# A graph network on one Trainium2 core: the destination rows of x are gathered by POOL in the attention stage, no longer in the node stage

## The chip, the cores and the metric

The kernel runs on one core of a Trainium2 chip. The metric is the device time of one execution in microseconds (us), the median of three runs. The profile comes from one more execution. Its engines are named as in the profile: PE (TensorE), DVE (VectorE), ACT (ScalarE), POOL (GpSimd) and SP (SyncE, which here issues transfers only).

## What is computed

Two graph layers with a layer norm ahead of each, over 100,000 nodes of 128 features and 25,000 edges sorted by destination:

```python
h = jnp.maximum(_layernorm(x, axis=-1), 0.0)
x = x + _L0_gnn_ref(h, edge_index, ...)   # attention: 4 heads, softmax over the edges of a destination, self loops included
h = jnp.maximum(_layernorm(x, axis=-1), 0.0)
x = x + _L1_gnn_ref(h, edge_index, ...)   # message W[type] @ h[src] summed by destination, then a GRU cell
```

The self loop makes the attention of a node without an incoming edge trivial (weight 1 on itself), so such a node needs its own row only. For an edge the kernel needs two rows of x: that of its source and that of its destination.

## The kernel before, in words

After some setup (0 to 47 us of the span) the kernel runs three stages, one after the other, with a barrier between them.

**The node stage** treats all 100,000 nodes as if no edge came in: 196 chunks of 512 nodes, each through layer norm, a matmul, a second layer norm and the GRU gates without messages, with a store to `x1_table` and one to `out`. It also prepares the next stage: `pick` on POOL (L572 to L581) gathers rows of x with indirect DMAs, 125 rows each, into the ring `nPICK` (8 buffers of four tiles), and SP stores each full buffer to a table in HBM (`store_picks`, L542). Before the change there are 400 such gathers, 2.04 for each chunk: 200 by `src_idx` into `x_src`, 200 by `dst_idx` into `x_dst`, in groups of four, sources and destinations in turn.

**The attention stage** runs over 50 chunks of 500 edges (four tiles of 125). SP loads the source rows `gXS` (ring of 4) and the destination rows `gXD` (ring of 8) in edge order from the two tables (`load_rows`, L963). DVE takes statistics (L67) and the variance (`gVE`, L888), POOL raises to the power -1/2 (`gRS`, L861, once for two chunks), DVE makes the shift (`gNB`, L896), ACT normalizes, PE transposes and multiplies, DVE and ACT do the softmax with segmented scans along the sorted edges (`attend`, L1066 to L1116), and `add_rows` (L1136) adds the destination's own row, read from `gXD`, into `gOUT`. POOL then scatters the tiles of `gOUT` to `x1_table` with four indirect DMAs for each chunk (L870).

**The message stage** runs over the same 50 chunks. There POOL gathers the source rows from `x1_table` with four indirect DMAs for each chunk (L848) and scatters the results with four (L870), beside three element operations.

The order of work on an engine is the order in which the program lists it. `skewed` (L48) writes it: in step n every entry (lag, body) runs for chunk n - lag, in the order of the entries. On POOL in the attention stage that was, in step n, `gRS` for chunk n-1 (odd chunks only) and the scatter of chunk n-9; on DVE in step n: shift of n-3, weight sums of n-7, statistics of n-1, reciprocals of n-7, variance of n-1, `attend` of n-5, `add_rows` of n-7. Engines wait for each other through semaphores alone. `x_out` counts the chunks that `add_rows` has finished, `own_landed` the arrival of `gXD`.

Of the kernel before, what the change touches and what calls it, by code (L numbers as in the profile page):

```python
# [7 lines left out]
F32 = mybir.dt.float32  # L8
# [4 lines left out]
F = 128  # L13
ROWS = 125
TILES = 4
# [32 lines left out]
def skewed(chunks, stages):  # L48


    stages = [(st[0], st[1], st[2] if len(st) > 2 else 0) for st in stages]
    last_lag = max(lag + more for lag, _, more in stages)
    for n in range(chunks + last_lag):
        for lag, body, more in stages:
            if 0 <= n - lag < chunks + more:
                body(Step(n - lag))


def fills(chunks, depth, slot):

    return (chunks - slot + depth - 1) // depth
# [9 lines left out]
def build(nc, x, src, dst, etype, W, att_src, att_dst, bias, msg_W, msg_b, w_ih, w_hh, b_ih, b_hh, out):  # L71
    N, E = x.shape[0], src.shape[0]
    NODE_CHUNKS, EDGE_CHUNKS, EDGE_TILES = -(-N // NODES), E // CHUNK, E // ROWS
# [3 lines left out]
    x1_table = nc.dram_tensor("x1_table", (N, F), F32).ap()  # L77
    x1_edges = nc.dram_tensor("x1_edges", (E, F), F32).ap()
    x_src = nc.dram_tensor("x_src", (E, F), F32).ap()
    x_dst = nc.dram_tensor("x_dst", (E, F), F32).ap()  # L80

    with ExitStack() as ctx:
        def sb(name, shape, dt=F32):
# [29 lines left out]
        src_idx = sb("src_idx", [ROWS, EDGE_TILES], U32)  # L113
# [345 lines left out]
        def chunk_rows(table, c):  # L459

            return table[bass.ds(c.n * CHUNK, CHUNK), :].rearrange("(j p) f -> p j f", p=ROWS)

        with ExitStack() as dctx:
# [46 lines left out]

                return c.n == NODE_CHUNKS - 1 and N % NODES != 0

            PICKS = 2 * EDGE_TILES

            def picks_of(c):

# [2 lines left out]
            with nc.Block() as block:  # L519
                @block.sync  # L520
                def _(sp):
                    def load(c):
                        if c.has_before(8):
                            sp.wait_ge(norm0, c.n - 7)
                            sp.wait_ge(x1, c.n - 7)
                        sp.dma_start(X[c.slot(8)][:, :, :], rows_of(x, c)).then_inc(x_landed[c.slot(8)], 16)

                    def store_x1(c):
                        sp.wait_ge(x1, c.n + 1)
                        if overlaps(c):  # L530
                            p = c.before(1)
                            sp.wait_ge(x1_stored[p.slot(8)], 16 * p.uses(8))
                        sp.dma_start(rows_of(x1_table, c), X1[c.slot(8)][:, :, :]).then_inc(x1_stored[c.slot(8)], 16)

                    def store_out(c):
                        sp.wait_ge(outsum, c.n + 1)
                        if overlaps(c):
                            p = c.before(1)
                            sp.wait_ge(out_stored[p.slot(4)], 16 * p.uses(4))
                        sp.dma_start(rows_of(out, c), OUT[c.slot(4)][:, :, :]).then_inc(out_stored[c.slot(4)], 16)  # L540

                    def store_picks(c):  # L542
                        for q in picks_of(c):
                            if q % TILES == TILES - 1:
                                g = Step(q // TILES)
                                sp.wait_ge(picked[g.slot(8)], 16 * TILES * g.uses(8))
                                sp.dma_start(chunk_rows((x_src, x_dst)[g.slot(2)], Step(g.n // 2)), PICK[g.slot(8)][:, :, :]).then_inc(pick_stored[g.slot(8)], 16)

                    skewed(NODE_CHUNKS, [(0, load), (6, store_x1), (14, store_out), (3, store_picks)])
                    for i, s in enumerate(pick_stored):  # L550
                        sp.wait_ge(s, 16 * fills(2 * EDGE_CHUNKS, 8, i))
                    for i, s in enumerate(x1_stored):
                        sp.wait_ge(s, 16 * fills(NODE_CHUNKS, 8, i))
                    for i, s in enumerate(out_stored):
                        sp.wait_ge(s, 16 * fills(NODE_CHUNKS, 4, i))

                @block.gpsimd
                def _(pool):
                    def rstds(c):

                        b = c.slot(4)
                        pool.wait_ge(ve, c.n + 1)
                        if c.has_before(4):
                            pool.wait_ge(norm0, c.n - 3)
                            pool.wait_ge(nb, c.n - 3)
                        if c.has_before(7):
                            pool.wait_ge(norm1, c.n - 6)
                            pool.wait_ge(norm1a, c.n - 6)
                        pool.tensor_tensor(RS[b][:, :, :], VE[b][:, :, :], minus_half[:, 0:2 * TILES].rearrange("p (k j) -> p k j", k=2),  # L569
                                           ALU.pow).then_inc(rstd, 1)  # L570

                    def pick(c):  # L572
                        for q in picks_of(c):
                            g = Step(q // TILES)
                            j = q % TILES
                            if j == 0 and g.has_before(8):
                                pool.wait_ge(pick_stored[g.slot(8)], 16 * (g.uses(8) - 1))
                            t = g.n // 2 * TILES + j
                            pool.indirect_dma_start(out=PICK[g.slot(8)][:, j, :], out_offset=None, in_=x,  # L579
                                                    in_offset=bass.IndirectOffsetOnAxis(ap=(src_idx, dst_idx)[g.slot(2)][:, t:t + 1], axis=0),  # L580
                                                    bounds_check=N - 1, oob_is_err=False).then_inc(picked[g.slot(8)], 16)  # L581

                    skewed(NODE_CHUNKS, [(1, rstds, 3), (0, pick)])
# [268 lines left out]
        def edge_rstd(pool, s, c):  # L852

            if c.slot(2) == 0:
                return
            p = c.slot(4) // 2
            pool.wait_ge(s.ve, c.n + 1)
            if c.has_before(4):
                pool.wait_ge(s.norm, c.n - 3)
                pool.wait_ge(s.nb, c.n - 3)  # L860
            pool.tensor_tensor(s.RS[p][:, :, :], s.VE[p][:, :, :], minus_half[0:ROWS, :].rearrange("p (k j) -> p k j", k=2),  # L861
                               ALU.pow).then_inc(s.rstd, 1)
# [8 lines left out]
                                        in_=s.OUT[b][:, j, :], in_offset=None,  # L871
                                        bounds_check=N - 1, oob_is_err=False).then_inc(s.scattered[b], 16)

        def edge_stats(dve, s, c, tiles):
            dve.wait_ge(s.gathered[c.slot(4)], 16 * tiles * c.uses(4))
            dve.wait_ge(s.own_landed[c.slot(4)], 16 * c.uses(4))
            if c.has_before(4):
                dve.wait_ge(s.nb, c.n - 3)
            for X in (s.XS, s.XD):
                for pair in range(TILES // 2):  # L880
                    i = pair_stats(dve, s.ST[c.slot(4)][:, (0 if X is s.XS else TILES):], X[c.slot(len(X))], pair)
            i.then_inc(s.bn, 1)
# [50 lines left out]
        with ExitStack() as gctx:  # L933
# [22 lines left out]
            with nc.Block() as block:  # L956
                @block.sync
                def _(sp):
                    def store_own(c):

                        sp.wait_ge(s.x_out, c.n + 1)
                        sp.dma_start(chunk_rows(x1_edges, c), s.OUT[c.slot(4)][:, :, :]).then_inc(own_stored[c.slot(4)], 16)
                    def load_rows(c):  # L963
                        b = c.slot(4)
                        if c.has_before(4):
                            sp.wait_ge(s.norm, c.n - 3)
                        sp.dma_start(s.XS[b][:, :, :], chunk_rows(x_src, c)).then_inc(s.gathered[b], 16)
                        if c.has_before(8):
                            sp.wait_ge(s.x_out, c.n - 7)
                        sp.dma_start(s.XD[c.slot(8)][:, :, :], chunk_rows(x_dst, c)).then_inc(s.own_landed[b], 16)  # L970

                    skewed(EDGE_CHUNKS, [(0, load_rows), (2, lambda c: load_keep_cut(sp, s, c, (lmm, mx, lift))), (9, store_own)])
                    for i, m in enumerate(own_stored):
                        sp.wait_ge(m, 16 * fills(EDGE_CHUNKS, 4, i))

                @block.gpsimd
                def _(pool):
                    skewed(EDGE_CHUNKS, [(1, lambda c: edge_rstd(pool, s, c)),
                                                  (9, lambda c: scatter(pool, s, c, x1_table))])
                    wait_scatters(pool, s)  # L980

# [71 lines left out]
                def _(dve):  # L1053
# [74 lines left out]
                    def add_rows(c):  # L1128
# [4 lines left out]
                        if c.has_before(4):  # L1133
# [4 lines left out]
                                          ALU.add).then_inc(s.x_out, 1)  # L1138

                    skewed(EDGE_CHUNKS, [(3, lambda c: edge_shift(dve, s, c)),  # L1140
                                                 (7, weight_sums), (1, lambda c: edge_stats(dve, s, c, 1)),
                                                 (7, reciprocals), (1, lambda c: edge_variance(dve, s, c)), (5, attend, 1), (7, add_rows)])

        end_phase()
# [205 lines left out]
```

## Time and profile before

| what | value |
|---|---|
| median of 3 runs | 2960.24 us (2957.72 to 2962.82) |
| the profiled execution, its own time | 2958.8 us |
| its span | 2957.1 us |
| node stage | about 47 to 1256 us |
| attention stage | about 1257 to 1918 us |
| message stage | about 1924 to 2957 us |
| busy over the span | PE 79%, DVE 79%, POOL 78%, ACT 61% |

The times of the stages are read from the first and the last instructions of their lines. Busy shares over the whole span mix three stages with different limits, so the prediction reads each stage by itself. In the groups of instructions an engine's wait is put down to what ended it; "issue" is time for which the profile shows no wait. For POOL such time stands between two indirect DMAs in a row.

### The profile page before, as it was taken

How to read it: one execution, taken by the hardware profiler on the slowest of the kernel's cores; microseconds unless marked ns; L12 is line 12 of the kernel's file. 1: busy time of each engine (PE TensorE's matmuls, PEld its weight loads, DVE VectorE, ACT ScalarE, POOL GpSimd, SP SyncE). 2: the span in 40 equal slices, each digit the busy share in tenths (PEclk: the TensorE clock that was granted, in tenths of full speed). 3: DMA queues.
4: the chain of work that ended last, by engine and by line, in shares of the span. 5: the costliest groups of instructions: out<-in, count | busy, mean ns of one | idle time of the engine just before them, and what ended most of it. 6: DMA issues, size and time to landing. Idle time of an engine off the chain costs nothing. (4 is left out here: it accounts for less than half of the span.)

```text
span 2957.1 us, 37707 instructions
## 1 busy us (share of the span) xinstructions
PE 2334.2 (79%) x8967; PEld 1296.3 (44%) x8967; DVE 2340.0 (79%) x4955; ACT 1801.5 (61%) x4260; POOL 2296.6 (78%) x1369
## 2 busy tenths in 40 slices
PE   3999999999999999758777777548877778777785
PEld 2555555555555555434443444224333333333342
DVE  4899999999999999869999999737455544555563
ACT  1888888888888888657777777423233322233231
POOL 3888888888888888425665666678888888888897
PEclk9999999999999999978889888669888888887887
DMA  3565555555555555344444444233333223333341
GB/s 82 162 187 173 169 178 183 171 176 174 181 176 176 177 176 176 116 115 111 118 122 122 123 123 117 64 101 92 83 90 91 81 82 83 95 92 85 83 100 35
DMA packets 381643, 372.59 MB, mean 126 GB/s; under 512 B 77622, under 2 KB 291644, under 8 KB 381424
## 3 DMA queue, kind: packets, MB, share of 16 engines
q1 hardware_dynamic: 301424, 309.90, 35.8%
q0 software_dynamic: 80000, 60.28, 8.5%
q8 instruction: 75, 1.23, 0.2%
q14 instruction: 144, 1.18, 0.1%
HBM read 206.59 MB, written 167.26 MB: 126 GB/s over the span
## 5 line engine op out<-in xcount | busy, mean ns | idle before, releaser
L780 PE MATMUL bank<-nH1T,whh_T 128*128 128x512 f32 x1176 | 537.7, 593 | 3.6 <-ACT nZ L729 3.5
L569 POOL TENSOR_TENSOR nRS<-nVE,minus_half 128x8 f32<-128x8 f32 x199 | 415.5, 2088 | 54.5 <-DVE nVE L615 48.8
L848 POOL DMA_INDIRECT mXS<-x_table,src_idx x200 | 342.2, 1711 | 80.1 <-issue 65.8
L870 POOL DMA_INDIRECT out<-mOUT,end_idx x200 | 334.6, 1673 | 55.8 <-issue 55.8
L579 POOL DMA_INDIRECT nPICK<-in_x,src_idx x200 | 305.2, 1526 | 70.3 <-issue 69.3
L870 POOL DMA_INDIRECT x_table<-gOUT,end_idx x200 | 294.1, 1471 | 69.2 <-issue 58.9
L1215 PE MATMUL bank<-mHM,msgW_sb 128*128 128x500 f32 x800 | 345.3, 585 | 0.0
L579 POOL DMA_INDIRECT nPICK<-in_x,dst_idx x200 | 305.4, 1527 | 50.5 <-issue 48.8
L694 ACT ACTIVATE nHN<-nX,nNB,nRS 128x128 f32<-128x128 f32 x784 | 320.4, 479 | 7.9 <-DVE nNB L626 7.9
L67 DVE BATCH_NORM_STATS2 nST<-nX 128x6 f32<-128x256 f32 x784 | 297.7, 422 | 9.5 <-DMA nX<-in_x 2.8
L904 ACT ACTIVATE mHN<-mXS,mNB,mRS 125x128 f32<-125x128 f32 x200 | 82.2, 484 | 349.4 <-DVE mNB L896 349.4
L780 PEld LDWEIGHTS bank<-nH1T,whh_T 128*128 128x128 f32 x1176 | 208.6, 191 | 192.1 <-issue 192.0
L896 DVE SCALAR_TENSOR_TENSOR mNB<-mST,mRS 125x8 f32<-125x8 f32 x50 | 31.6, 632 | 306.4 <-POOL mRS L861 306.4
L861 POOL TENSOR_TENSOR gRS<-gVE,minus_half 125x16 f32<-125x16 f32 x25 | 81.5, 3259 | 243.3 <-DVE gVE L888 243.3
L1281 DVE SCALAR_TENSOR_TENSOR mHM<-mTYPE,mH 128x500 f32<-128x500 int32 x400 | 242.0, 667 | 3.0 <-ACT mH L925 3.0
L1215 PEld LDWEIGHTS bank<-mHM,msgW_sb 128*128 128x128 f32 x800 | 153.0, 191 | 183.7 <-issue 178.9
L761 PE MATMUL bank<-W_sb,nHT 128*128 128x128 f32 x1568 | 230.8, 291 | 0.6 <-ACT nHT L713 0.2
L761 PEld LDWEIGHTS bank<-W_sb,nHT 128*128 128x128 f32 x1568 | 193.0, 194 | 46.1 <-issue 43.5
L914 PE MATMUL bank<-ident,mHN 125*128 125x125 f32 x400 | 72.1, 340 | 178.1 <-ACT mHN L904 178.1
L788 PE MATMUL bank<-ident,nD 128*128 128x128 f32 x784 | 124.3, 282 | 103.0 <-DVE nOUT L679 102.8
L737 ACT ACTIVATE nNN<-nNT,bih 128x512 f32<-128x512 f32 x196 | 141.5, 722 | 90.0 <-DVE nNT L652 89.9
L705 ACT ACTIVATE nH1N<-nX,nNB,nRS 128x128 f32<-128x128 f32 x392 | 169.2, 479 | 2.7 <-DVE nNB L626 2.7
(183 smaller groups left out, 5523.7 us busy)
## 6 DMA issues: line engine op xcount, KB each, us to landing
nX<-in_x SPq DMA_DIRECT2D x196, 256.0 KB
x_table<-nX SPq DMA_DIRECT2D x196, 256.0 KB, 3.4
out<-nOUT SPq DMA_DIRECT2D x196, 256.0 KB
gKC<-e_keep_cut SPq DMA_DIRECT2D x50, 500.0 KB, 6.4
mKC<-e_keep_cut SPq DMA_DIRECT2D x50, 500.0 KB, 6.6
x_src<-nPICK SPq DMA_DIRECT2D x50, 250.0 KB
x_dst<-nPICK SPq DMA_DIRECT2D x50, 250.0 KB
gXS<-x_src SPq DMA_DIRECT2D x50, 250.0 KB
```

The source lines that it names most:

```text
L67: return dve.bn_stats(ST[:, 2 * pair:2 * pair + 2, :].rearrange("p j s -> p (j s)"), X[:, 2 * pair:2 * pair + 2, :].rearrange("p j f -> p ...
L569: pool.tensor_tensor(RS[b][:, :, :], VE[b][:, :, :], minus_half[:, 0:2 * TILES].rearrange("p (k j) -> p k j", k=2), ALU.pow).then_inc(rstd, 1)
L579: pool.indirect_dma_start(out=PICK[g.slot(8)][:, j, :], out_offset=None, in_=x, in_offset=bass.IndirectOffsetOnAxis(ap=(src_idx, dst_idx)[ ...
L694: i = act.activation(HN[c.slot(2)][:, j, :], X[c.slot(8)][:, j, :], ACT.Identity, bias=NB[b][:, 0, j:j + 1], scale=RS[b][:, 0, j:j + 1])
L705: i = act.activation(H1N[c.slot(2)][:, j, :], X1[c.slot(8)][:, j, :], ACT.Identity, bias=NB[b][:, 1, j:j + 1], scale=RS[b][:, 1, j:j + 1])
L737: act.activation(NN[b][:, :], NT[b][:, :], ACT.Tanh, bias=bih[:, 2:3]).then_inc(nn, 1)
L761: i = pe.matmul(P_W[:, j * F:(j + 1) * F], HT[c.slot(2)][:, j * 128:(j + 1) * 128], W_sb[:, :], start=False, stop=(j == TILES - 1))
L780: i = pe.matmul(P[:, :], whh_T[:, g, :], H1T[c.slot(6)][:, :], start=True, stop=True)
L848: pool.indirect_dma_start(out=s.XS[b][:, j, :], out_offset=None, in_=table, in_offset=bass.IndirectOffsetOnAxis(ap=src_idx[:, t:t + 1], ax ...
L870: pool.indirect_dma_start(out=to, out_offset=bass.IndirectOffsetOnAxis(ap=end_idx[:, t:t + 1], axis=0), in_=s.OUT[b][:, j, :], in_offset=None,
L1215: pe.matmul(P_M[:, 0:CHUNK], msgW_sb[:, t, :], HM[ETYPES * c.slot(2) + t][:, :], start=(t == 0), stop=False).then_inc(msg_used, 1)
L1281: dve.scalar_tensor_tensor(HM[ETYPES * b + t][:, :], TYPE[k][:, :], float(t), s.H[c.slot(len(s.H))][:, 0, :], ALU.is_equal, ALU.mult).then ...
```

## The change

The node stage gathers source rows only: 200 gathers in place of 400 and 50 stores to HBM in place of 100. The table `x_dst` is gone. In the attention stage SP no longer loads `gXD`. In its place POOL gathers the four tiles of a chunk from x with four indirect DMAs straight into `gXD`, as the first entry of each step, for chunk n itself; before the first of them it waits until the ring's buffer is free (`x_out`). DVE's statistics wait for the four arrivals. The diff, its core:

```diff
-            PICKS = 2 * EDGE_TILES
+            PICKS = EDGE_TILES
...
-                            t = g.n // 2 * TILES + j
+                            t = g.n * TILES + j
                             pool.indirect_dma_start(out=PICK[g.slot(8)][:, j, :], out_offset=None, in_=x,
-                                                    in_offset=bass.IndirectOffsetOnAxis(ap=(src_idx, dst_idx)[g.slot(2)][:, t:t + 1], axis=0),
+                                                    in_offset=bass.IndirectOffsetOnAxis(ap=src_idx[:, t:t + 1], axis=0),
...
-        def edge_stats(dve, s, c, tiles):
+        def edge_stats(dve, s, c, tiles, own_tiles=1):
             dve.wait_ge(s.gathered[c.slot(4)], 16 * tiles * c.uses(4))
-            dve.wait_ge(s.own_landed[c.slot(4)], 16 * c.uses(4))
+            dve.wait_ge(s.own_landed[c.slot(4)], 16 * own_tiles * c.uses(4))
...
-                        if c.has_before(8):
-                            sp.wait_ge(s.x_out, c.n - 7)
-                        sp.dma_start(s.XD[c.slot(8)][:, :, :], chunk_rows(x_dst, c)).then_inc(s.own_landed[b], 16)
...
-                    skewed(EDGE_CHUNKS, [(1, lambda c: edge_rstd(pool, s, c)),
+                    def gather_own(c):
+                        if c.has_before(8):
+                            pool.wait_ge(s.x_out, c.n - 7)
+                        for j in range(TILES):
+                            t = c.n * TILES + j
+                            pool.indirect_dma_start(out=s.XD[c.slot(8)][:, j, :], out_offset=None, in_=x,
+                                                    in_offset=bass.IndirectOffsetOnAxis(ap=dst_idx[:, t:t + 1], axis=0),
+                                                    bounds_check=N - 1, oob_is_err=False).then_inc(s.own_landed[c.slot(4)], 16)
+
+                    skewed(EDGE_CHUNKS, [(0, gather_own), (1, lambda c: edge_rstd(pool, s, c)),
                                                   (9, lambda c: scatter(pool, s, c, x1_table))])
```

The line numbers of the changed kernel are one lower than those of before from the removed declaration on (L860 for L861), and a few higher behind the new function.

POOL at the start of the attention stage before, from its first instruction to the third power; x4 or x8 counts neighbours alike, and four gathers or scatters make a chunk:

```order
L861 TENSOR_TENSOR gRS<-gVE,minus_half 125x16 x4
L870 DMA x_table<-gOUT,end_idx 100000x128 x4
L861 TENSOR_TENSOR gRS<-gVE,minus_half 125x16
L870 DMA x_table<-gOUT,end_idx 100000x128 x8
L861 TENSOR_TENSOR gRS<-gVE,minus_half 125x16
```

The same place now, L979 being the new gather:

```order
L979 DMA gXD<-in_x,dst_idx 125x128 x8
L860 TENSOR_TENSOR gRS<-gVE,minus_half 125x16
L979 DMA gXD<-in_x,dst_idx 125x128 x4
L869 DMA x_table<-gOUT,end_idx 100000x128 x4
L979 DMA gXD<-in_x,dst_idx 125x128 x4
L860 TENSOR_TENSOR gRS<-gVE,minus_half 125x16
L869 DMA x_table<-gOUT,end_idx 100000x128 x4
```

These rows begin behind the gathers of chunks 0 to 6 and three powers. Between two powers stand eight gathers and eight scatters now, where eight scatters stood; a power stands behind the gather of the chunk after its own.

SP in the same stage before, one step of its steady part:

```order
L962 DMA x_edges<-gOUT 125x4x128
L967 DMA gXS<-x_src 125x4x128
L970 DMA gXD<-x_dst 125x4x128
L834 DMA gKC<-e_keep_cut 128x2x500
```

And now, where one transfer of four has left the queue and the others have kept their order:

```order
L961 DMA x_edges<-gOUT 125x4x128
L966 DMA gXS<-x_src 125x4x128
L833 DMA gKC<-e_keep_cut 128x2x500
```

POOL in the node stage before, two steps of its steady part:

```order
L569 TENSOR_TENSOR nRS<-nVE,minus_half 128x8
L579 DMA nPICK<-in_x,dst_idx 125x128 x2
L569 TENSOR_TENSOR nRS<-nVE,minus_half 128x8
L579 DMA nPICK<-in_x,dst_idx 125x128
L579 DMA nPICK<-in_x,src_idx 125x128
```

And now, where one gather is left between two powers:

```order
L568 TENSOR_TENSOR nRS<-nVE,minus_half 128x8
L578 DMA nPICK<-in_x,src_idx 125x128
```

## Rows read from the trace of the kernel before

**Rows 1.** Busy time in stretches of the node and attention stages (us; x counts instructions)

```profile
core 0: us, PE busy (x) PEld busy (x) DVE busy (x) ACT busy (x) POOL busy (x), PEclk, DMA share, GB/s
...
1150.00:1200.00 50.00, 45.85 (x222) 27.38 (x220) 48.66 (x119) 43.57 (x92) 43.62 (x26) 1.00 0.56 175
...
1500.00:1700.00 200.00, 152.58 (x523) 80.69 (x521) 200.00 (x372) 150.04 (x470) 121.89 (x74) 0.88 0.48 123
```

**Rows 2.** DVE in time order at two steps of the attention stage (start, duration)

```profile
1529.91 0.68 DVE L1136 TENSOR_TENSOR gOUT<-gSCALED,gXD 125x512 f32<-125x512 f32 x1
...
1542.25 0.69 DVE L1136 TENSOR_TENSOR gOUT<-gSCALED,gXD 125x512 f32<-125x512 f32 x1
```

**Rows 3.** POOL in time order over two chunks of the attention stage

```profile
1520.01 3.29 POOL L861 TENSOR_TENSOR gRS<-gVE,minus_half 125x16 f32<-125x16 f32 x1 [6.62 <-DVE gVE L888]
...
1535.75 1.19 POOL L870 DMA_INDIRECT x_table<-gOUT,end_idx  x1 [0.30 <-issue]
1544.73 3.29 POOL L861 TENSOR_TENSOR gRS<-gVE,minus_half 125x16 f32<-125x16 f32 x1 [7.80 <-DVE gVE L888]
```

**Rows 4.** Groups of instructions: busy time and mean, then idle time before them

```profile
L848 POOL DMA_INDIRECT mXS<-x_table,src_idx x200 | 342.2, 1711 | 80.1 <-issue 65.8 <-ACT mHN L904 14.3
L870 POOL DMA_INDIRECT out<-mOUT,end_idx x200 | 334.6, 1673 | 55.8 <-issue 55.8
...
L579 POOL DMA_INDIRECT nPICK<-in_x,dst_idx x200 | 305.4, 1527 | 50.5 <-issue 48.8 <-DVE nH1N L643 0.9 <-DVE nNB L626 0.7
...
L870 POOL DMA_INDIRECT x_table<-gOUT,end_idx x200 | 294.1, 1471 | 69.2 <-issue 58.9 <-DVE gOUT L1136 10.3
...
L861 POOL TENSOR_TENSOR gRS<-gVE,minus_half 125x16 f32<-125x16 f32 x25 | 81.5, 3259 | 243.3 <-DVE gVE L888 243.3
```

**Rows 5.** POOL, the last scatter of the attention stage, with DVE at rest

```profile
1916.39 1.19 POOL L870 DMA_INDIRECT x_table<-gOUT,end_idx  x1 [0.30 <-issue]
```

**Rows 6.** POOL, a gather at the start of the message stage, with DVE at rest

```profile
1930.42 1.27 POOL L848 DMA_INDIRECT mXS<-x_table,src_idx  x1 [0.30 <-issue]
```

**Rows 7.** POOL, scatters in a row beside a saturated DVE, once round DVE's step

```profile
1857.87 2.01 POOL L870 DMA_INDIRECT x_table<-gOUT,end_idx  x1 [0.30 <-issue]
...
1869.53 2.01 POOL L870 DMA_INDIRECT x_table<-gOUT,end_idx  x1 [0.30 <-issue]
```

**Rows 8.** DVE in the message stage: eight masks with two inputs in SBUF

```profile
2308.88 4.78 DVE L1281 SCALAR_TENSOR_TENSOR mHM<-mTYPE,mH 128x500 f32<-128x500 int32 x8
```

**Rows 9.** POOL at the same time

```profile
2309.74 5.03 POOL L870 DMA_INDIRECT out<-mOUT,end_idx  x1 [0.30 <-issue]
```

**Rows 10.** DVE at the start of the attention stage: first statistics, first finished chunk

```profile
1264.30 0.76 DVE L67 BATCH_NORM_STATS2 gST<-gXS 125x6 f32<-125x256 f32 x2 [11.08 <-DMA gXD<-x_dst]
...
1319.80 0.69 DVE L1136 TENSOR_TENSOR gOUT<-gSCALED,gXD 125x512 f32<-125x512 f32 x1
```

**Rows 11.** SP at the start of the attention stage: its first transfer

```profile
1256.70 0.28 SPq L967 DMA_DIRECT2D gXS<-x_src  x1
```

**Rows 12.** The gathers of L579: time from issue to landing

```profile
DMA to landing us min/median/max: 3.4/4.5/6.8
```

**Rows 13.** DVE near the end of the node stage: starts of L652, once a step

```profile
1204.01 0.73 DVE L652 SCALAR_TENSOR_TENSOR nNT<-bank,bhh,nR 128x512 f32<-128x512 f32 x1
...
1210.01 0.73 DVE L652 SCALAR_TENSOR_TENSOR nNT<-bank,bhh,nR 128x512 f32<-128x512 f32 x1
1210.66 0.16 DVE L615 TENSOR_SCALAR nVE<-nST 128x8 f32<-128x8 f32 x1
1215.48 0.73 DVE L652 SCALAR_TENSOR_TENSOR nNT<-bank,bhh,nR 128x512 f32<-128x512 f32 x1
```

**Rows 14.** POOL at the start of the node stage: one step

```profile
60.98 1.68 POOL L569 TENSOR_TENSOR nRS<-nVE,minus_half 128x8 f32<-128x8 f32 x1
...
65.82 1.68 POOL L569 TENSOR_TENSOR nRS<-nVE,minus_half 128x8 f32<-128x8 f32 x1
```

**Rows 15.** DVE at the start of the node stage: a variance beside a gather

```profile
60.42 0.50 DVE L615 TENSOR_SCALAR nVE<-nST 128x8 f32<-128x8 f32 x1
```

More of the change, by code:

```diff
@@ L79, in build @@
     x_src = nc.dram_tensor("x_src", (E, F), F32).ap()
-    x_dst = nc.dram_tensor("x_dst", (E, F), F32).ap()
     with ExitStack() as ctx:
@@ L546, in store_picks @@
                                 sp.wait_ge(picked[g.slot(8)], 16 * TILES * g.uses(8))
-                                sp.dma_start(chunk_rows((x_src, x_dst)[g.slot(2)], Step(g.n // 2)), PICK[g.slot(8)][:, :, :]).then_inc(pick_stored[g.slot(8)], 16)
+                                sp.dma_start(chunk_rows(x_src, g), PICK[g.slot(8)][:, :, :]).then_inc(pick_stored[g.slot(8)], 16)
                     skewed(NODE_CHUNKS, [(0, load), (6, store_x1), (14, store_out), (3, store_picks)])
                     for i, s in enumerate(pick_stored):
-                        sp.wait_ge(s, 16 * fills(2 * EDGE_CHUNKS, 8, i))
+                        sp.wait_ge(s, 16 * fills(EDGE_CHUNKS, 8, i))
                     for i, s in enumerate(x1_stored):
@@ L1140, in _ @@
                     skewed(EDGE_CHUNKS, [(3, lambda c: edge_shift(dve, s, c)),
-                                                 (7, weight_sums), (1, lambda c: edge_stats(dve, s, c, 1)),
+                                                 (7, weight_sums), (1, lambda c: edge_stats(dve, s, c, 1, TILES)),
                                                  (7, reciprocals), (1, lambda c: edge_variance(dve, s, c)), (5, attend, 1), (7, add_rows)])
```

## The prediction

> **What bounds the kernel now.** I read busy time by stretches first, then each engine in order of time inside a stage, and only then the groups. In the node stage DVE is busy 48.66 of 50 us and POOL 43.62; in the steady attention stage DVE is busy all 200 of 200 us, POOL only 121.89 [rows 1]. The reader is to see that DVE sets the pace in both stages that the change touches, and that POOL has much less room than its share over the span (78%) suggests. In the attention stage `add_rows` starts at 1529.91 and at 1542.25: 12.34 us for a chunk, 24.7 for two [rows 2]. POOL's pattern repeats every two chunks: one power at 1520.01, then eight scatters, the last from 1535.75 to 1536.94, then 7.80 us of waiting for DVE's `gVE`, and the next power at 1544.73 [rows 3]. So POOL works 24.72 - 7.80 = 16.9 us of 24.7, and the room for more is 7.8 us for each pair of chunks. The whole question is whether eight more gathers fit there.
>
> **The change part by part. First, what a gather and a scatter cost POOL.** Both are indirect DMAs: POOL is busy with one and then about 0.30 us goes by before the next ("issue"). With DVE at rest a scatter takes 1.19 + 0.30 = 1.49 us [rows 5] and a gather 1.27 + 0.30 = 1.57 [rows 6], so a gather costs 0.08 more. Beside a busy DVE both get longer. Over the attention stage the 200 scatters took 294.1 us and stood idle 69.2, of which 10.3 waited for data: (294.1 + 69.2 - 10.3) / 200 = 1.765 us each [rows 4]. Eight of them last longer than one step of DVE, so they meet nearly all of its instructions and the mean is a fair sample. For a gather I add the 0.08: 1.845 us. The nearest gathers beside a busy DVE, those of the node stage by `dst_idx`, agree: (305.4 + 50.5) / 200 = 1.78 [rows 4]. The bounds: below, 1.49 and 1.57, as if DVE never disturbed POOL; above, the message stage, (334.6 + 55.8) / 200 = 1.95 for a scatter and (342.2 + 65.8) / 200 = 2.04 for a gather, its data waits left out [rows 4]. Near the upper end also stands the one place where POOL scatters without a pause beside a saturated DVE: six in the 11.66 us from 1857.87 to 1869.53, 1.94 each [rows 7]. But a DVE that has to wait for POOL is at rest a quarter of the time, and a quarter of 1.49 and three quarters of 1.94 make 1.83. I take 1.765, the row of the stage itself; both ends stay for the range.
>
> Why DVE disturbs POOL is seen best where it is largest: DVE runs eight masks with two inputs in SBUF from 2308.88 to 2313.66 [rows 8], and the scatter issued at 2309.74 takes 5.03 us, to 2314.77 [rows 9]. That is the end of the masks plus 1.1 us, about one undisturbed scatter: POOL was held until DVE let go. The attention stage has many such operations (the scans, `gUV`, `gARG`).
>
> The Trainium skill, page "SBUF — State Buffer", section "Who interferes with whom", says that a DVE instruction in a 2-port mode holds up GpSimd's descriptor writing, and that `tensor_tensor` did not in its probe, since its second input takes the read side of the shared ports only. The row of the 5.03 us scatter disagrees for these indirect DMAs. By that rule POOL would run at the undisturbed price, +46 us, which is the first rival below. The Trainium skill's page "SBUF — State Buffer" also advises, in "Summary: rules for kernel authors", to issue a DMA from the ACT or SP queue where it is to hide under a DVE operation; this change takes 50 loads the other way, from SP to POOL.
>
> **Second, the sum for the attention stage.** A pair of chunks now holds one power (3.3 us, 81.5 / 25 [rows 4]), eight scatters and eight gathers: 3.3 + 8 x 1.765 + 8 x 1.845 = 32.2 us against DVE's 24.7. It doesn't fit: 14.8 us are added into 7.8 us of room. Even undisturbed it is 3.3 + 11.9 + 12.6 = 27.8. POOL becomes the bound, at about 16.1 us a chunk.
>
> The stage doesn't start in that state, since scatters begin in step 9 only. POOL starts where SP starts now, at 1256.70 [rows 11]. It needs 4 x 1.57 = 6.3 us for a chunk's gathers, and they land 3.4 to 6.8 us after issue [rows 12], so the first four have landed at about 1256.7 + 4.7 + 4.5 = 1266, against DVE's first statistics at 1264.30 now [rows 10]. Chunks then follow every 6.3 us, with the powers of chunks 1 and 3 (3.3 us each) in the same queue: DVE's first `attend`, which needs the fifth chunk, comes some 6 us later than now. What is queued behind POOL's new wait for a free buffer are the power and the scatters. It first applies in step 8, for the end of `add_rows` of chunk 0, at 1319.80 + 0.69 = 1320.5 now [rows 10], so 1326.5. Step 9's gather needs DVE's next step as well, 12.34 us later: 1338.9. From there on POOL has more to do in each step than DVE, and never waits again. Its remaining work: 200 scatters x 1.765 = 353.0; the gathers of chunks 9 to 49, 164 x 1.845 = 302.6; 21 powers x 3.3 = 69.3; together 724.9 us. End: 1338.9 + 724.9 = 2063.8. Now the last scatter ends at 1916.39 + 1.19 = 1917.6 [rows 5]. **Attention stage: +146 us.** With the bounds of the prices: 298.0 + 257.5 + 69.3 = 624.8, end 1963.7, +46; and 390.0 + 334.6 + 69.3 = 793.9, end 2132.8, +215.
>
> Who waits for POOL: DVE, for the power (through `gNB`) and for `gXD`. I ask whether that loop could be slower than POOL's own work. DVE needs 12.3 us after the power, POOL returns to the next wait for DVE some 25 us later, so it doesn't close. The ring of 8 and the scatters' ring of 4 have slack of the same size. SP loses a transfer and a wait, which frees nothing that anyone waits for.
>
> **Third, the node stage.** 200 gathers (305 us busy) and 50 stores leave. At the steady step DVE starts L652 at 1204.01 and 1210.01, every 6.00 us [rows 13], and is all but saturated [rows 1]; POOL's gathers hide behind that. The gap to the following start, 5.47 us, isn't the missing gathers: the kernel has run out of chunks to load there, and one pair of statistics on `nX` is gone as well. I take 0 for the steady part. In the first steps it is different: the power starts at 60.98 and 65.82, every 4.84 us, and the second one right behind the queue's gather (no idle time is shown before it) [rows 14]. Until the gates come in, some 3 steps can shorten by up to 1.57 us each, before PE's chain of matmuls is next: between 0 and -5 us, and I take -2. Stores and gathers of that stage use HBM at 175 GB/s [rows 1] with nobody waiting, so their traffic is worth 0.
>
> Message stage: the same instructions, 0. If POOL's backlog ended later than the last `add_rows`, it is in the sum already.
>
> **Sum.** 146 - 2 = +144 us. On the profiled execution's 2958.8 us this gives 3102.8; the median lies 1.4 us above that execution, so 3104.
>
> **The rivals.**
> 1. POOL is the bound and DVE's disturbance is never felt, or hardly (2-input operations don't hold the descriptors, DVE's pauses fall where POOL works): +46 to +90, 3005 to 3050. The 5.03 us scatter and 1.471 us against 1.19 speak against it; that DVE rests a quarter of the time speaks for a part of it. (This is where the rule of the Trainium skill, page "SBUF — State Buffer", section "Who interferes with whom", would lead.)
> 2. POOL is the bound and the queue is worse than any stage shows: eight indirect DMAs in 16 us with landings that delay DVE, or each DMA meeting a held port as in the message stage: +195 to +240, 3155 to 3200. At the message stage's prices the sum is +215 - 2.
> 3. The gathers hide and DVE stays the bound: +6 for the later start and -2 for the node stage, 2964. Against it stands the arithmetic: 12.6 us of undisturbed gathers into 7.8 us. It would need a gather under 0.98 us, and no row has one.
> 4. Faster: the gathers in the node stage hold up DVE. In the first steps a variance of 0.16 us took 0.50 [rows 13, 15] beside a gather. At 0.34 us a step, 196 steps give -67 us, and with the attention stage hidden (+6) the kernel takes about 2898. It decides as soon as DVE's 6.00 us step holds such waits; but L615 takes 0.16 there [rows 13]. Even then the attention stage must cost under 67 us.
>
> **How the numbers follow.** POOL the bound at 1.65 to 1.9 us for a DMA, my forecast: 0.80, +100 to +190. Rival 1: 0.10. Rival 2: 0.06. Rival 3: 0.02. Rival 4: 0.02. The predicted time is 3104. The range takes the forecast's span and the near part of rivals 1 and 2: 3040 to 3165. Within 0.2% means within 6 us of 2960, about what three runs can tell; of rival 3 half is in it. Faster 0.02, same 0.01, slower 0.97.
>
> **What would show it.** In the changed profile POOL should be busy over 80% of each stretch of the attention stage with only "issue" before its DMAs, DVE about 77% busy in place of 100% with idle time ended by POOL's `gRS` or by the DMA of `gXD`, and `add_rows` every 16 us. A scatter's mean should stay near 1.47 us and a gather's near 1.55. The node stage should keep its 6.00 us. It would be wrong if DVE stayed saturated (rival 3), if the node step fell below 5.9 us (rival 4), or if POOL showed idle time that DVE ends, which would mean a loop that I ruled out.

## The result, and the profile after

| | before | after |
|---|---|---|
| median | 2959.07 us (2957.72 to 2962.82, 4 runs) | 3139.86 us (3130.22 to 3142.76, 4 runs) |
| profiled execution, its own time | 2958.8 us | 3130.22 us |
| its span | 2957.1 us | 3128.5 us |

The changed kernel is slower by 180.8 us, a ratio of 1.0603 (95% interval 1.0577 to 1.063). The forecast was 3104 us in 3040 to 3165. Of four runs of the changed kernel the profiled one is the fastest, 9.6 us under the median, so the trace accounts for +171.4 us.

Busy time by stretches of the kernel after (columns as in [rows 1]):

```profile
1150.00:1200.00 50.00, 45.60 (x226) 27.99 (x227) 48.50 (x117) 43.73 (x92) 32.48 (x17) 1.00 0.45 139
1500.00:1700.00 200.00, 130.00 (x385) 72.81 (x383) 148.32 (x277) 111.85 (x346) 170.99 (x103) 0.77 0.35 90
```

In the node stage POOL lost 11 us of work in 50 and DVE's 48.50 stayed: DVE still sets the pace there. In the attention stage the roles changed: DVE fell from 200 us of 200 to 148.32, POOL rose from 121.89 to 170.99, and POOL is not idle in the rest, as its groups show. Busy time, mean, and idle time before them, of the attention stage from POOL's step 9 on (1339.10 to 2091.20):

```profile
L979 POOL DMA_INDIRECT gXD<-in_x,dst_idx x164 | 300.0, 1829 | 51.9 <-issue 48.5 <-DVE gOUT L1141 3.5
L869 POOL DMA_INDIRECT x_table<-gOUT,end_idx x200 | 274.6, 1373 | 63.9 <-issue 59.0 <-DVE gOUT L1141 4.9
L860 POOL TENSOR_TENSOR gRS<-gVE,minus_half 125x16 f32<-125x16 f32 x21 | 63.2, 3009 | 0.7
```

Of these 752.1 us only 6.8 are waits for another engine (the groups show 9.1, of which 2.26 lie ahead of 1339.15). The power waited 243.3 us for DVE before [rows 4]; over the whole stage it now waits 2.2. DVE is the one that waits (the whole execution):

```profile
L67 DVE BATCH_NORM_STATS2 gST<-gXS 125x6 f32<-125x256 f32 x100 | 37.9, 420 | 124.4 <-issue 93.2 <-DMA gXD<-in_x,dst_idx 31.1
...
L895 DVE SCALAR_TENSOR_TENSOR gNB<-gST,gRS 125x8 f32<-125x8 f32 x50 | 8.2, 164 | 79.3 <-POOL gRS L860 79.3
```

The 203.7 us of idle time are DVE's: 79.3 for the power, 31.1 for the landing of `gXD`. The 93.2 of "issue" have no releaser in the profile; they stand before the same statistics, which wait for the four gathers, so they are most likely the same wait. The stages in time order, POOL, start and duration: its first gather, its step 9, two powers seventeen pairs of chunks apart with one pair between them shown in full, the last scatter, and the first gather of the message stage.

```profile
1253.19 1.34 POOL L979 DMA_INDIRECT gXD<-in_x,dst_idx  x1 [28.17 <-issue]
...
1339.15 1.34 POOL L979 DMA_INDIRECT gXD<-in_x,dst_idx  x1 [2.26 <-DVE gOUT L1141]
...
1423.70 3.36 POOL L860 TENSOR_TENSOR gRS<-gVE,minus_half 125x16 f32<-125x16 f32 x1
...
1623.81 2.95 POOL L860 TENSOR_TENSOR gRS<-gVE,minus_half 125x16 f32<-125x16 f32 x1
1626.99 1.26 POOL L869 DMA_INDIRECT x_table<-gOUT,end_idx  x1 [0.23 <-issue]
1628.55 1.70 POOL L869 DMA_INDIRECT x_table<-gOUT,end_idx  x1 [0.30 <-issue]
1630.55 1.19 POOL L869 DMA_INDIRECT x_table<-gOUT,end_idx  x1 [0.30 <-issue]
1632.05 1.19 POOL L869 DMA_INDIRECT x_table<-gOUT,end_idx  x1 [0.30 <-issue]
1633.54 2.10 POOL L979 DMA_INDIRECT gXD<-in_x,dst_idx  x1 [0.30 <-issue]
1635.95 1.48 POOL L979 DMA_INDIRECT gXD<-in_x,dst_idx  x1 [0.30 <-issue]
1637.73 2.65 POOL L979 DMA_INDIRECT gXD<-in_x,dst_idx  x1 [0.30 <-issue]
1640.69 1.26 POOL L979 DMA_INDIRECT gXD<-in_x,dst_idx  x1 [0.30 <-issue]
...
1657.58 2.94 POOL L860 TENSOR_TENSOR gRS<-gVE,minus_half 125x16 f32<-125x16 f32 x1
...
1992.93 2.95 POOL L860 TENSOR_TENSOR gRS<-gVE,minus_half 125x16 f32<-125x16 f32 x1
...
2089.97 1.19 POOL L869 DMA_INDIRECT x_table<-gOUT,end_idx  x1 [0.30 <-issue]
2096.07 1.30 POOL L847 DMA_INDIRECT mXS<-x_table,src_idx  x1 [4.92 <-issue]
```

The pair shown takes 33.77 us (from power to power); the mean of the seventeen from 1423.70 to 1992.93 is 33.48. The last scatter ends at 2091.16 against 1917.6 before, +173.6. From there to the end of the span are 1037.3 us against 1039.5 before, and most of these 2.2 us lie ahead of the first gather (4.92 us of idle time; before, 6.53). The four scatters behind the power are nearly undisturbed (1.19 to 1.70 us); the gathers behind them take 2.10, 1.48, 2.65 and 1.26. DVE at that time (start, duration; the rows left out stand close behind each other) tells why:

```profile
1626.79 0.17 DVE L895 SCALAR_TENSOR_TENSOR gNB<-gST,gRS 125x8 f32<-125x8 f32 x1 [4.15 <-POOL gRS L860]
...
1637.37 0.65 DVE L1120 TENSOR_TENSOR gARG<-gL,gMX 128x500 f32<-128x500 f32 x1
1637.94 0.67 DVE L1121 TENSOR_TENSOR gARG<-gL,gMX 128x500 f32<-128x500 f32 x1
1638.53 0.68 DVE L1141 TENSOR_TENSOR gOUT<-gSCALED,gXD 125x512 f32<-125x512 f32 x1
```

The gather issued at 1637.73 ends at 1640.38. Less an undisturbed 1.27 it began at 1639.11, the moment DVE's row of two-input operations ends (1639.21). One of DVE's two steps in this pair starts when the power is done (1626.79), the other at 1644.14, 2.2 us behind the end of POOL's next four gathers. In both, the row of two-input operations comes some 5 to 12 us after that start, and gathers stand in POOL's queue then: in the second step too, those of 1652.02 and 1654.93 take 2.61 and 2.63 us.

### The profile page after: what moved, and what is told of

Its sections match the earlier page's. It is cut to its first block and busy times, and to the rows that moved or that the text cites. A ratio compares the mean times of both kernels' runs of the same rounds, so it can differ in the third digit from the quotient of the medians.

```text
span 3128.5 us, 37607 instructions
## 1 busy us (share of the span) xinstructions
PE 2387.0 (76%) x8967; PEld 1331.1 (43%) x8967; DVE 2341.2 (75%) x4955; ACT 1807.3 (58%) x4260; POOL 2376.9 (76%) x1369
## 5 line engine op out<-in xcount | busy, mean ns | idle before, releaser
L568 POOL TENSOR_TENSOR nRS<-nVE,minus_half 128x8 f32<-128x8 f32 x199 | 423.0, 2126 | 355.7 <-DVE nVE L614 348.6
L979 POOL DMA_INDIRECT gXD<-in_x,dst_idx x200 | 351.7, 1758 | 98.5 <-issue 86.4
L578 POOL DMA_INDIRECT nPICK<-in_x,src_idx x200 | 358.1, 1790 | 59.9 <-issue 59.7
L869 POOL DMA_INDIRECT x_table<-gOUT,end_idx x200 | 274.6, 1373 | 63.9 <-issue 59.0
L903 ACT ACTIVATE mHN<-mXS,mNB,mRS 125x128 f32<-125x128 f32 x200 | 82.2, 484 | 344.0 <-DVE mNB L895 344.0
L1040 ACT ACTIVATE gEX<-gARG 128x1500 f32<-128x1500 f32 x50 | 72.7, 1453 | 220.1 <-DVE gARG L1121 220.1
L1005 PE MATMUL bank<-gH,W_sb 128*128 128x500 f32 x100 | 88.9, 988 | 114.8 <-DVE gQV L1087 113.9
```

The lines of the kernel that those rows point to most:

```text
L869: pool.indirect_dma_start(out=to, out_offset=bass.IndirectOffsetOnAxis(ap=end_idx[:, t:t + 1], axis=0), in_=s.OUT[b][:, j, :], in_offset=None,
L979: pool.indirect_dma_start(out=s.XD[c.slot(8)][:, j, :], out_offset=None, in_=x, in_offset=bass.IndirectOffsetOnAxis(ap=dst_idx[:, t:t + 1] ...
```

## The experiments

Each ratio is against the kernel before on the same chip (medians 2956.9 to 2958.9 us), with its 95% interval.

### Which half of the change costs

**node_only**: only the node stage changes. SP fills `gXD` from rows of x in plain order, and POOL gathers nothing in the attention stage.

```diff
+                        if c.has_before(8):
+                            sp.wait_ge(s.x_out, c.n - 7)
+                        sp.dma_start(s.XD[c.slot(8)][:, :, :], chunk_rows(x, c)).then_inc(s.own_landed[b], 16)
...
-                    skewed(EDGE_CHUNKS, [(0, gather_own), (1, lambda c: edge_rstd(pool, s, c)),
+                    skewed(EDGE_CHUNKS, [(1, lambda c: edge_rstd(pool, s, c)),
```

> The node part alone: 200 gathers in the node stage, attention as before; SP loads gXD with contiguous rows of x in place of the rows of x_dst (same bytes, other rows, so the result isn't the reference's). Theory Q (the loss is POOL's queue in the attention stage and nothing else): -2 to -5 us against before, 2954 to 2957, with the steady node step at 6.00 us. Rival N (the gathers in the node stage held DVE up and part of the gain is hidden in the +181): node step below 5.9 us, -20 us or more, under 2940.

2953.42 us, 0.9986 (0.9977 to 0.9995): -4.7 us. DVE is busy 48.66 of the 50 us, as before.

**attention_only**: the node stage of before (400 gathers), the attention stage of the change.

```diff
-            PICKS = EDGE_TILES
+            PICKS = 2 * EDGE_TILES
```

> The attention part alone: the node stage keeps its 400 gathers and 100 stores, the table of destination rows is still written but not read; POOL gathers gXD as in the change. Theory Q: all of the loss, +176 to +186 us, 3136 to 3145, pairs of chunks every 33.8 us. Rival N: over +200 us.

3141.58 us, 1.0625 (1.0609 to 1.0641): +183.5. The halves add up, -4.7 + 183.5 = 178.8 against 180.8. All of the loss is in the attention stage; that it is POOL's queue there, the runs below show.

**late_picks**: the kernel before, where no gather runs in the first ten steps of the node stage and 2.15 a step run after that.

```diff
-                return range(c.n * PICKS // NODE_CHUNKS, (c.n + 1) * PICKS // NODE_CHUNKS)
+                return range(max(0, c.n - 10) * PICKS // (NODE_CHUNKS - 10), max(0, c.n - 9) * PICKS // (NODE_CHUNKS - 10))
```

> The kernel before, with the gathers of the node stage begun in its chunk 10 (2.15 a chunk from there on, all 400 kept). It tells where the 4.7 us of the run with the node part alone came from. If from the first steps, where POOL's queue of a power and two gathers sets the pace at 4.85 us: -4 to -9 us, 2948 to 2954. If from less work all along the stage: within 1.5 us of before.

2953.24 us, 0.9983 (0.9974 to 0.9992): -5.7, with all 400 gathers still there. SP's first transfer of the attention stage is issued at 1251.50 against 1256.70 [rows 11]. So the small gain of the node stage comes from its first ten steps; the gathers of the other 186 cost nothing that these intervals could show.

### How much POOL can take

**two_tiles** and **one_tile**: POOL gathers two tiles of a chunk, or one, and SP loads the others from `x_dst`, which the node stage fills again.

```diff
+                        sp.dma_start(s.XD[c.slot(8)][:, 2:, :], chunk_rows(x_dst, c)[:, 2:, :]).then_inc(s.own_loaded[b], 16)
...
-                        for j in range(TILES):
+                        for j in range(2):
```

> Node stage as before; of each chunk's four destination tiles SP loads two from the table and POOL gathers two. Theory Q: POOL's pair of chunks is 16.9 us before plus 4 gathers at 1.57 to 2.2 us, 23.2 to 25.7 us, against DVE's 24.7: 0 to +30 us, 2959 to 2990. Rival L (each gather into gXD costs by its landing or by a loop between POOL and DVE, in proportion to the gathers): half of the loss, +80 to +95 us, 3040 to 3055.

> Node stage as before; SP loads three of the four destination tiles of a chunk, POOL gathers one. Theory H (POOL's time for a pair of chunks is the undisturbed price of each DMA, 1.49 us for a scatter and 1.57 for a gather, plus the power, plus 5.2 to 6.3 us in which DVE holds POOL up, however many DMAs there are; two_tiles gave 26.8 us): 3.4 + 11.9 + 3.1 + 5.2 = 23.6 us, under DVE's 24.7, so within 8 us of before, 2955 to 2966. Theory M (each gather costs its 2.2 to 2.4 us that two_tiles showed, from the first one on): 16.9 + 2 x 2.4 = 21.7 us, hidden with room to spare. Theory L (in proportion to the gathers): +17 to +46 us.

two_tiles: 2992.74 us, 1.0114 (1.0098 to 1.0129), +34.7. That is 5 us above what the account by POOL's queue allowed, and far under the rival's 80. one_tile: 2954.64 us (ten runs, one of them 7818.89), 0.9991 (0.9981 to 1.0001), hidden, with DVE at 200.00 of 200 again. The price turns between one tile and two; one_tile doesn't tell its first two theories apart, as both have it hidden. POOL in time order, two_tiles, the same gather two chunks apart:

```profile
1600.78 2.10 POOL L986 DMA_INDIRECT gXD<-in_x,dst_idx  x1 [0.30 <-issue]
...
1617.38 3.37 POOL L862 TENSOR_TENSOR gRS<-gVE,minus_half 125x16 f32<-125x16 f32 x1
...
1627.54 2.10 POOL L986 DMA_INDIRECT gXD<-in_x,dst_idx  x1 [0.30 <-issue]
```

26.76 us a pair. Power 3.37, eight scatters at 1.49 and four gathers at 1.57 undisturbed make 21.57, so 5.2 us of a pair are disturbance. In the changed kernel it is 33.77 - (2.95 + 11.92 + 12.56) = 6.3 us. With a third more DMAs the disturbance grew by a fifth: in these two runs it belongs more to DVE's step than to the DMA.

**no_scatter**: the changed kernel without the attention stage's scatters.

```diff
-                    skewed(EDGE_CHUNKS, [(0, gather_own), (1, lambda c: edge_rstd(pool, s, c)),
-                                                  (9, lambda c: scatter(pool, s, c, x1_table))])
-                    wait_scatters(pool, s)
+                    skewed(EDGE_CHUNKS, [(0, gather_own), (1, lambda c: edge_rstd(pool, s, c))])
```

> The changed kernel without the 200 scatters of the attention stage (x1_table isn't updated, so the result isn't the reference's). POOL then has 8 gathers and a power for a pair of chunks, about 18 us in DVE's 24.7. Theory Q: DVE sets the pace again, add_rows every 12.3 us, 2955 to 2970 us in all. Rival L (the gathers' own latency to gXD slows DVE, whatever else POOL does): the step stays at 15 us or more, over 3060 us.

2956.12 us, 0.9991 (0.9981 to 1.0001). Busy time by stretches:

```profile
1500.00:1700.00 200.00, 153.53 (x524) 81.57 (x523) 200.00 (x373) 150.25 (x475) 122.18 (x73) 0.88 0.40 104
```

This is [rows 1] again, DVE at 200.00 and POOL at 122.18. Eight gathers a pair are as good as eight scatters; neither their landings nor the place of the new wait costs more than the 2.7 us between this run and node_only. The loss is the sum of both on one queue.

**power_first**: the changed kernel with the power ahead of the gathers in each step, which gives DVE its power sooner.

```diff
-                    skewed(EDGE_CHUNKS, [(0, gather_own), (1, lambda c: edge_rstd(pool, s, c)),
+                    skewed(EDGE_CHUNKS, [(1, lambda c: edge_rstd(pool, s, c)), (0, gather_own),
```

> The changed kernel with the power ahead of the gathers in each step of POOL. Theory Q/H (only the sum of POOL's work counts): a pair stays at 32.5 to 35 us and the kernel within 30 us of the changed one, 3110 to 3165. Rival P (a part of the loss is DVE waiting for the power behind four gathers): the kernel gains 50 us or more.

3153.21 us, 1.0661 (1.0644 to 1.0679), 13 us above the changed kernel. The steady pair is the same, 33.82 us (1501.66 to 1535.48). The start is later, the first `add_rows` at 1334.8 in place of 1325.2, as the powers wait 26.6 us for `gVE` with the gathers queued behind them. The order on a full queue doesn't shorten the steady part.

### What makes POOL's DMAs longer

**dve_light** and **scans_light**: the changed kernel, where DVE's softmax operations with two inputs in SBUF (dve_light, eleven a chunk) or its three scans alone (scans_light) work on 4 columns of 500. All else of the stage runs.

```diff
+LIGHT = 4
...
-                            dve.tensor_tensor_scan(MX[:, 1:CHUNK + 1], KC[:, 1, :], TOP[:, :], MX[:, 0:1], ALU.add, ALU.max).then_inc(mx, 1)
+                            dve.tensor_tensor_scan(MX[:, 1:LIGHT + 1], KC[:, 1, 0:LIGHT], TOP[:, 0:LIGHT], MX[:, 0:1], ALU.add, ALU.max).then_inc(mx, 1)
```

> The changed kernel with DVE's softmax operations of two inputs in SBUF, in the attention stage, cut to 4 of 500 columns (instructions, waits and transfers stay; the attention's arithmetic is left out, so the result isn't the reference's). POOL stays the bound, its instructions are the same. Theory H: without DVE's hold a pair costs 3.0 + 11.9 + 12.6 = 27.5 to 28.5 us, a gather's mean falls from 1.76 to 1.27 to 1.35 us, the kernel takes 2980 to 3015 us. Rival D (the longer gathers come from the DMA queue or from HBM, not from DVE): the gather's mean stays over 1.6 us and the kernel over 3080 us.

> The changed kernel with only the three scans of the attention stage cut to 4 of 500 columns (they have two inputs in SBUF; their arithmetic is left out, so the result isn't the reference's); the element operations of two inputs keep their size. Theory H (both kinds hold POOL in proportion to their time, 3.6 of about 9 us a chunk): a pair of chunks falls from 33.8 to 30 to 32 us, 3040 to 3095 us in all. If the scans alone hold POOL: 28.5 us and 2990 to 3010. If the element operations alone do: 33 us or more, over 3110.

dve_light: 2994.26 us, 1.0122 (1.0102 to 1.0142), 146 us under the changed kernel with the same 400 DMAs, powers and waits on POOL. Groups and POOL in time order, dve_light:

```profile
L980 POOL DMA_INDIRECT gXD<-in_x,dst_idx x200 | 262.0, 1310 | 92.9 <-issue 86.0 <-DVE gOUT L1142 6.6 <-ACT gHN L904 0.3
...
1511.72 2.94 POOL L861 TENSOR_TENSOR gRS<-gVE,minus_half 125x16 f32<-125x16 f32 x1
...
1540.17 2.94 POOL L861 TENSOR_TENSOR gRS<-gVE,minus_half 125x16 f32<-125x16 f32 x1
```

A gather takes 1.31 us in place of 1.76 and a pair 28.45 us, of which 27.42 is the undisturbed sum: 1.0 us of disturbance is left of 6.3. scans_light lies between: 3054.80 us, 1.0322 (1.0303 to 1.0341), a gather 1.42 us, a pair 30.41 us. The scans make a good half of it (33.77 - 30.41 = 3.4 of 5.3 us), the element operations the rest. Both kernels leave out the softmax on the other columns, but POOL's instructions and what they move are the same, and POOL waits for other engines no more than in the changed kernel (11 and 16 us in the whole stage against 19).

**gap_only**: the kernel before, with a wait of DVE for its own previous mask ahead of each next one of the eight masks in the message stage. Nothing is taken away.

```diff
+                            if t:
+                                dve.wait_ge(masked, ETYPES * c.n + t)
```

> The kernel before, with one thing changed in the message stage: each of the eight masks waits for the one ahead of it to end, so that DVE lets go of its operands seven times where it ran 4.8 us in one piece. The work is the same. Theory H (POOL is held while DVE runs operations of two inputs in SBUF back to back, and gets in when one has really ended): the scatters and gathers of 5.0 us fall to under 2 us, about 3.2 us less for each chunk, -120 to -165 us, 2795 to 2840. Rival B (a short gap doesn't let POOL in): the 5 us stay and become longer, 0 to +40 us.

2827.32 us, 0.9555 (0.9541 to 0.957): -131.6 us. Groups of POOL, gap_only:

```profile
L848 POOL DMA_INDIRECT mXS<-x_table,src_idx x200 | 267.7, 1339 | 84.3 <-issue 65.3 <-ACT mHN L904 18.9
L870 POOL DMA_INDIRECT out<-mOUT,end_idx x200 | 262.7, 1313 | 55.9 <-issue 55.9
```

Before they took 1.711 and 1.673 us [rows 4]. In time order, gap_only, DVE's masks and POOL beside them:

```profile
2307.21 5.86 DVE L1283 SCALAR_TENSOR_TENSOR mHM<-mTYPE,mH 128x500 f32<-128x500 int32 x5
```

```profile
2311.16 1.46 POOL L870 DMA_INDIRECT out<-mOUT,end_idx  x1 [0.19 <-issue]
2312.93 1.25 POOL L870 DMA_INDIRECT out<-mOUT,end_idx  x1 [0.30 <-issue]
```

Eight masks ran in 4.78 us and held a scatter for 5.03 [rows 8, 9]; now five take 5.86, and scatters pass in 1.46 and 1.25. DVE does the same work, more slowly, and the kernel gets faster: what holds POOL is not that DVE works but that it goes on without a pause. The saving is 400 DMAs x about 0.37 us = 146 us, less 15 given back elsewhere.

**msg_dve**: the kernel before, with POOL's two element operations of the message stage (`D`, `D2`) on DVE.

```diff
-                    skewed(EDGE_CHUNKS, [(8, h_minus_n), (11, lambda c: scatter(pool, s, c, out)),
+                    skewed(EDGE_CHUNKS, [(11, lambda c: scatter(pool, s, c, out)),
...
+                                                 (2, lambda c: edge_variance(dve, s, c)), (8, h_minus_n), (7, candidate), (8, keep_share), (9, mix), (6, total)])
```

> The kernel before, with one thing moved off POOL in the message stage, which has the same eight indirect DMAs for a chunk: POOL's two element operations (1.45 and 1.39 us a chunk) run on DVE, which is busy 54% there. Theory Q (POOL is the bound there too): 2.8 to 3.0 us less a chunk, -120 to -160 us, 2800 to 2840. Rival: another chain bounds that stage, less than -50 us.

2885.83 us, 0.9754 (0.9738 to 0.977): -71 us, where more was expected. In time order, DVE and then POOL, two chunks of msg_dve:

```profile
2323.84 4.79 DVE L1272 SCALAR_TENSOR_TENSOR mHM<-mTYPE,mH 128x500 f32<-128x500 int32 x8
...
2328.63 0.66 DVE L1300 TENSOR_TENSOR mD<-mH,mNN 128x500 f32<-128x500 f32 x1
...
2335.62 4.78 DVE L1272 SCALAR_TENSOR_TENSOR mHM<-mTYPE,mH 128x500 f32<-128x500 int32 x8
```

```profile
2324.70 5.66 POOL L870 DMA_INDIRECT out<-mOUT,end_idx  x1 [0.31 <-issue]
...
2335.79 5.79 POOL L848 DMA_INDIRECT mXS<-x_table,src_idx  x1 [0.30 <-issue]
```

The held DMA takes 5.66 or 5.79 us in place of 5.03, and the means rose to 1.863 (scatter) and 1.802 (gather). The two lengths have different causes, and the chunks take them in turn. The scatter of 2324.70 was issued 0.86 us behind the first mask, as before, and ended at 2330.36; less an undisturbed 1.19 it began at 2329.17, not at the end of the masks (2328.63) but at that of the added operation behind them (2329.29): there it stands in one piece with the masks and lengthens the hold. The gather of 2335.79 was issued only 0.17 us behind the first mask, and less 1.27 it began at 2340.31, when the masks ended (2340.40): the hold isn't longer there, the DMA only met all of it. The expectation counted what left POOL and neither of the two.

### A version that beats both

**best_c**: the kernel before with the edits of msg_dve, gap_only and late_picks.

> The kernel before, with POOL's two element operations of the message stage on DVE, the waits between the masks, and the 400 gathers of the node stage spread over chunks 10 to 195 instead of 0 to 195. Theory H: the two gains of the message stage add up until another engine bounds it (PE is busy 75% there): -200 to -260 us, 2695 to 2760. Rival B: -75 us, like the first part alone, 2885.

2703.39 us, 0.9135 (0.9121 to 0.9149): -255.5 us, more than the three alone (-71 - 132 - 6 = -209). Busy time by stretches of the message stage, the kernel before and then best_c:

```profile
2200.00:2600.00 400.00, 303.53 (x809) 149.17 (x807) 208.50 (x383) 115.90 (x249) 352.42 (x207) 0.84 0.33 85
```

```profile
2200.00:2600.00 400.00, 382.65 (x1143) 185.11 (x1142) 337.67 (x611) 167.25 (x361) 332.89 (x237) 0.99 0.46 127
```

PE is busy 382.65 of 400 us and bounds the stage now; its granted clock rose from a mean of 0.84 to 0.99 of the upper level, 2.4 GHz. That the three edits together bring 46 us more than their sum may be due to the waits, with which the moved operations no longer lengthen a hold, or to that clock; no run separates the two.

## Why the prediction was right or wrong

**What held.** POOL becomes the bound of the attention stage. The node stage keeps its step (-2 forecast, -4.7 measured alone, in its first steps as argued; late_picks shows it). The loop through DVE doesn't close. Rival 3 fell with the arithmetic: eight gathers for a pair don't fit, two do. Rival 4 fell with node_only, which gained 4.7 us and not 67. Rival 1 needed a DVE that hardly disturbs POOL; dve_light is that case, and costs +37 us where the change costs +181. Rival 2's prices were reached by the gathers alone (2.13 us against its 2.04); the scatters stayed under them (1.67 against 1.95), and so did the sum.

**What held by luck.** Step 9 of POOL was put at 1338.9 and starts at 1339.15, but two errors cancel in it. POOL's first gather starts at 1253.19 and not at 1256.70, as the node stage ends sooner, and from there to step 9 it takes 86.0 us where 82.2 were reckoned. By the whole sum, which has the node stage's -2 apart, step 9 is 2.2 us late, and the 2.2 us that the end of the kernel is shorter, put at 0, make up for that.

**The step that failed is the size of one term, the price of a DMA** "I take 1.765 [...] For a gather I add the 0.08: 1.845 us". From step 9 on:

| term | forecast | measured | difference |
|---|---|---|---|
| 164 gathers | 302.6 | 300.0 + 48.5 = 348.5 (2.13 each) | +45.9 |
| 200 scatters | 353.0 | 274.6 + 59.0 = 333.6 (1.67 each) | -19.4 |
| 21 powers | 69.3 | 63.2 | -6.1 |
| waits for others | 0 | 6.8 (9.1 less 2.26 ahead of step 9) | +6.8 |
| sum | 724.9 | 752.1 | +27.2 |

That is the miss of the trace: 3130.2 against 3102.8 is 27.4 us. The other 8 us lie between the profiled run and the median: forecast 1.4, found 9.6. What spreads the changed kernel's runs over 12.5 us, where before they spread over 5, was not tried and stays open. The trace has one hint: of its seventeen pairs eleven take 33.7 to 34.4 us and six 32.6 to 32.8, where every pair before took 24.7, so a few pairs more of the longer kind would make the difference.

The mean of 1.765 was called a fair sample, as eight scatters last longer than a step of DVE. But before, POOL was in DMAs for only 13.6 of 24.7 us, and the disturbance of a pair was 8 x (1.765 - 1.49) = 2.2 us. Scaled to sixteen DMAs the forecast put it at 4.4. It is 6.3. DVE's two-input operations offer about the same hold in every step, and a POOL that never leaves the queue of DMAs takes it, with little regard to how many it has: 5.2 us a pair with twelve, and already in [rows 7] 11.66 - 6 x 1.49 = 2.7 us for one step of DVE, 5.4 for two. The mean over both kinds, (33.77 - 2.95) / 16 = 1.93 us, is that of [rows 7], the one place of the trace where POOL scattered without a pause. The argument that set this row aside, that a DVE at rest a quarter of the time makes 1.83 of it, is what failed: in the pair shown DVE rests while POOL is in the power or in DMAs that take their undisturbed time, and works its dense part when POOL gathers. Over seventeen pairs the mean is (33.48 - 2.97) / 16 = 1.91, 2.97 being the mean power there, and the disturbance 6.0 us. dve_light shows the cause (6.3 to 1.0 us), two_tiles and the changed kernel how it scales.

**The signs.** POOL over 80% busy: 85%. DVE about 77%: 74%. `add_rows` every 16 us: 16.9. A scatter near 1.47 and a gather near 1.55: 1.37 and 1.76, wrong both ways, since the order of the queue against DVE's step shares the hold out unevenly. The gathers carry 5.1 of the 6.3 us in the pair above and 4.8 of 6.0 over the seventeen; that the order decides it is read from the trace, not tested.

**The rule.** By the Trainium skill's page "SBUF — State Buffer", section "Who interferes with whom", as it was read for rival 1, `tensor_tensor` would leave POOL's descriptor writing alone. The runs decide against that reading for indirect DMAs: cutting such operations took a gather from 1.76 to 1.31 us, and a pause between two-input operations took the message stage's DMAs from 1.67 and 1.71 to 1.31 and 1.34. The same section of the Trainium skill also says that a DVE instruction with two inputs in SBUF contends with a GpSimd instruction that reads SBUF, and with this the runs agree: the row numbers of these DMAs (`dst_idx`, `end_idx`) lie in SBUF. That it is the reading of the row numbers which is held was not tested. The Trainium skill's advice on that page, in "Summary: rules for kernel authors", to issue a DMA that is to hide under DVE from the ACT or SP queue, agrees with the +183.5 us of attention_only, of which the hold, by dve_light, is most.

## What to carry to other kernels

Before work moves to an engine, add up that engine's queue for one period in the stage where it arrives, and compare it with the pace setter's period: 16.9 us had 7.8 of room here, one tile a chunk fitted and two did not. Price an operation by the row where its engine is as dense as it will be after the change, not by the mean over a stage where it has pauses. If POOL issues indirect DMAs beside a DVE that runs two-input operations back to back, a wait between them is worth a run: it cost two lines here and brought 4.5%.

## What the runs showed of the hardware

- An indirect DMA of POOL is held as long as DVE's unbroken run of operations with two SBUF inputs goes on: 5.03 us behind eight masks, 5.66 issued as far behind the first of eight masks and one more, 1.20 to 1.58 with a wait between the masks. Scans and element operations both do it. Not every such run is unbroken for POOL without a wait: the gather of 1633.54 ended at 1635.64, so it was let in near 1634.4, where a scan of DVE ends and the next operation follows at once, and that of 1635.95 ended at 1637.43, let in near 1636.2, between a subtraction (L1112 of the changed kernel) and the scan behind it. DVE's program has a wait for one of its own earlier operations at both places (for `mx` and for `uv`), and none between the masks of before; but it has such waits at other places of the row too, where no DMA of this pair got in. What lets POOL in was not tried.
- Half the gathers in the node stage don't take half the time: 200 took 358.1 us there (1.79 each), where before the two kinds took 305 each (1.53). A lone gather may always meet the same part of DVE's step; no run tested it, and it cost no time.
